# Ten fields picked for every tile ahead of the first products, gathers in groups of four, and two places for products and packed pairs in a DLRM tower

### What does this kernel compute?

```python
e = jnp.stack([tbl_0[ids[:, 0]], ..., tbl_25[ids[:, 25]]], axis=1)    # 512 x 26 x 128
combined = jnp.concatenate([dense[:, None, :], e], axis=1)            # 512 x 27 x 128
interactions = jnp.einsum('bfd,bgd->bfg', combined, combined)
iu, ju = jnp.triu_indices(27, k=1)
z = jnp.concatenate([dense, interactions[:, iu, ju]], axis=1)
h = jnp.concatenate([z, dense], axis=1)                               # 512 x 607
h = jnp.maximum(h @ W_top1 + b_top1, 0.0)                             # 607 x 512
h = jnp.maximum(h @ W_top2 + b_top2, 0.0)                             # 512 x 256
y = h @ W_top3                                                        # 256 x 1
```

### What was edited?

- Ten fields are picked instead of twelve (field 3 and 7 are left to gathers), each for all 512 samples, and all ten ahead of the first products, which wait for the last of them.
- Each tile has 16 gathers in four groups of four: 64 gathers in 16 groups. The ring has 16 places instead of 24, so a group's gathers wait for the turn of the same group of the tile before.
- The ids of the ten fields stay resident and come in four loads on SyncE's queue; the first one came from ScalarE's queue before.
- `z` and `packed` have two places, used by even and odd tiles. `z` of odd tiles lies on partitions 64 to 90.
- The products of tile 1 stand ahead of layer 1 of tile 0 in TensorE's order. Layer 2 has a place in `spare` instead of in `h1p`, so layer 1 waits for the Relu of the tile before, and not for the output.
- 45 warm-up transposes instead of 40, and 24 fill transposes, ahead of layer 1 of tile 2 only.

```diff
-RING = 24
-TABLES, IDS = 3, 6
-WARM_UP = 40
-FILL = [20, 16]
-BEFORE = 8
-PICKED_ALL, PICKED_3, PICKED_2 = [8, 17, 18, 20, 25], [6, 11, 13, 14], [2, 3, 7]
-PICKED = PICKED_ALL + PICKED_3 + PICKED_2
+RING = 16
+TABLES = 3
+WARM_UP = 45
+FILL = 24
+PICKED = [8, 17, 18, 20, 25, 6, 11, 13, 14, 2]
 NP = len(PICKED)
-FROM = [0] * len(PICKED_ALL) + [1] * len(PICKED_3) + [2] * len(PICKED_2)
 ACT_LOTS = [2] * NP
+ID_LOADS = [range(0, 1), range(1, 3), range(3, 6), range(6, NP)]
...
-GROUPS_OF = [cut(NL + 1 + picked_before(t), NV) + [LATE_GROUP] for t in range(TILES)]
-GROUPS = [(t, g) for t in range(TILES) for g in GROUPS_OF[t]]
-FIRST = [sum(len(GROUPS_OF[k]) for k in range(t)) for t in range(TILES + 1)]
+TILE_GROUPS = cut(NL + 1 + NP, NV) + [LATE_GROUP]
+NG = len(TILE_GROUPS)
+GROUPS = [(t, g) for t in range(TILES) for g in TILE_GROUPS]
...
-        idb = sb("idb", [128, IDS, BATCH], i16)
+        idb = sb("idb", [128, NP, BATCH], i16)
...
-        z = sb("z", [NV, COLS, TB])
-        packed = sb("packed", [128, CHUNKS, TB])
+        z = sb("z", [2 * Q + NV, COLS, TB])
+        packed = sb("packed", [128, 2, CHUNKS, TB])
...
-        h2p = h1p[:, 0:N2 // TB, :].rearrange("p a b -> p (a b)")
-        last_h2p = spare[:, 0:N2]
+        h2p = spare[:, 0:N2]
         last_h1p = [gram[0][:, a:a + 2, :].rearrange("p a b -> p (a b)") for a in (0, BATCH_K // 2)]
-        last_h1p += [turned[1][:, 0, :], h1p[:, 0, :]]
+        last_h1p += [turned[0][:, 0, :], h1p[:, 0, :]]
...
+            return next(k for k, fields in enumerate(ID_LOADS) if m in fields)
+        def z_of(t):
+            a = 2 * Q * (t % 2)
+            return z[a:a + NV, :, :]
...
+            def load_ids(k):
+                f = parts(ID_LOADS[k])
+                sp.dma_start(idb[:, f, :].rearrange("p f s -> p (f s)"),
+                             ids_by_field[:, f.start * BATCH:f.stop * BATCH].to_broadcast([128, len(ID_LOADS[k]) * BATCH])
+                             ).then_inc(idb_in[k], 16)
...
                 sp.wait_ge(z_dve, GRAMS * (t + 1))
                 sp.wait_ge(z_act, GRAMS * (t + 1))
-                if t > 0:
-                    sp.wait_ge(h1_done, t)
+                if t > 1:
+                    sp.wait_ge(h1_done, t - 1)
                 skip = NL if t == LAST else 0
                 for c, r, j0, j1 in BLOCKS:
-                    sp.dma_start(packed[r:r + block_rows(j0, j1), c, :],
-                                 z[j0 + 1 - skip:NV - skip, j0 - skip:j1 - skip, :]).then_inc(packed_in, 16)
+                    sp.dma_start(packed[r:r + block_rows(j0, j1), t % 2, c, :],
+                                 z_of(t)[j0 + 1 - skip:NV - skip, j0 - skip:j1 - skip, :]).then_inc(packed_in[t % 2], 16)
             sp.dma_start(idx[:, :, :], ids.rearrange("(t p) f -> p t f", p=TB)).then_inc(ids_in, 16)
+            load_ids(0)
             load_table(0)
-            load_ids(sp, 1)
+            load_ids(1)
             load_table(1)
-            load_ids(sp, 2)
             load_table(2)
-            load_ids(sp, 3)
-            load_ids(sp, 4)
+            sp.dma_start(dense[:, :, :], dense_t.rearrange("d (t s) -> d t s", t=TILES)).then_inc(dense_in, 16)
+            load_ids(2)
             load_table(3)
-            sp.dma_start(dense[:, :, :], dense_t.rearrange("d (t s) -> d t s", t=TILES)).then_inc(dense_in, 16)
-            load_ids(sp, 5)
-            for m in (4, 5, 6, 7):
+            load_ids(3)
+            for m in range(4, NP):
                 load_table(m)
-                load_ids(sp, m + 2)
             sp.dma_start(w1d[:, :, :], w1_dense.rearrange("(c p) n -> p c n", p=D)).then_inc(w1d_in, 16)
-            load_table(8)
             load_w1p(0)
             load_w1p(1)
-            load_ids(sp, 10)
-            load_ids(sp, 11)
-            load_table(9)
-            load_table(10)
-            move_blocks(0)
-            load_table(11)
             sp.dma_start(w2s[:, :, :], w2.rearrange("(c p) n -> p c n", p=128)).then_inc(small_in, 16)
             sp.dma_start(b2s[:, :], b2.to_broadcast([128, N2])).then_inc(small_in, 16)
             sp.dma_start(w3s[:, :], w3.to_broadcast([128, N2])).then_inc(small_in, 16)
+            move_blocks(0)
             for t in range(1, TILES):
                 move_blocks(t)
...
             def stay_warm(n):
                 for k in range(n):
-                    nc.tensor.transpose(spare[:, k % C1 * TB:(k % C1 + 1) * TB], ident[:, :], ident[:, :])
...
             def products(t, first=0):
                 rows_of = ROWS - first
-                pe.wait_ge(kept, picked_before(t))
                 if t == 0:
-                    pe.wait_ge(pads_zero, 3)
+                    pe.wait_ge(kept, NP)
+                    pe.wait_ge(pads_zero, 4)
                     pe.wait_ge(dense_spread, 1)
                 for n in range(GRAMS):
                     if t > 0:
                         pe.wait_ge(z_dve, GRAMS * (t - 1) + n + 1)
                         pe.wait_ge(z_act, GRAMS * (t - 1) + n + 1)
-                    elif n == 1:
-                        pe.wait_ge(kept, BEFORE)
...
             def layer1(t):
                 if t > 0:
-                    pe.wait_ge(h2_ready, t)
+                    pe.wait_ge(h1_act, t)
...
             def layer2(t):
                 if t == 0:
                     pe.wait_ge(small_in, 48)
+                else:
+                    pe.wait_ge(h2_ready, t)
...
-            pick(3)
-            turn(2)
-            pick(4)
-            turn(3)
-            pick(5)
-            turn(4)
-            pick(6)
-            turn(5)
-            pick(7)
-            copied(FIRST[1])
+            for m in range(2, NP):
+                if m <= 5:
+                    turn(m - 2)
+                if m == 7:
+                    turn(4)
+                if m == 9:
+                    turn(5)
+                pick(m)
+            copied(NG)
             products(0)
-            pick(8)
             turn(6)
-            pe.wait_ge(z_dve, GRAMS)
-            pe.wait_ge(z_act, GRAMS)
-            pick(9)
             turn(7)
-            pick(10)
+            copied(2 * NG)
+            products(1)
             layer1(0)
-            turn(8)
-            pick(11)
-            turn(9)
+            turn(2 * NG)
+            turn(2 * NG + 1)
             layer2(0)
-            turn(10)
-            copied(FIRST[2])
-            products(1)
-            pe.wait_ge(kept, NP)
-            stay_warm(FILL[0])
-            turn(11)
-            stay_warm(FILL[1])
-            turn(12)
             layer1(1)
-            turn(13)
+            turn(2 * NG + 2)
             layer2(1)
-            turn(14)
-            copied(FIRST[3])
+            turn(2 * NG + 3)
+            copied(3 * NG)
             products(2)
-            turn(15)
-            stay_warm(FILL[0])
-            turn(16)
-            stay_warm(FILL[1])
+            turn(3 * NG)
+            stay_warm(FILL)
+            turn(3 * NG + 1)
             layer1(2)
-            turn(17)
-            copied(FIRST[4] - 1)
+            turn(3 * NG + 2)
+            copied(4 * NG - 1)
             products(LAST, first=NL)
             layer2(2)
-            turn(18)
+            turn(4 * NG - 1)
             last_dense()
-            copied(FIRST[4])
+            copied(4 * NG)
             late_products()
             last_early()
             last_layers()
...
             def gram_copy(t, n):
-                if t > 0 and n == 0:
-                    dve.wait_ge(packed_in, 16 * MOVES * t)
-                    dve.wait_ge(late_act, t)
+                if t > 1 and n == 0:
+                    dve.wait_ge(packed_in[t % 2], 16 * MOVES * (t // 2))
+                    dve.wait_ge(late_act, t - 1)
                 dve.wait_ge(gram_done, t * GRAMS + n + 1)
                 z_copy(nc.vector.tensor_copy, t, n, 1)
...
+            for m in range(3, NP):
+                if m in (3, 5):
+                    group_copy(m - 3)
+                if m == 8:
+                    group_copy(4)
+                mark(m)
+                table_rest(m)
+            w1d_sum()
             gram_copy(0, 0)
             gram_copy(0, 1)
-            mark(9)
-            table_rest(9)
             group_copy(6)
-            w1d_sum()
-            mark(10)
-            table_rest(10)
-            group_copy(8)
-            mark(11)
-            table_rest(11)
-            output(0)
-            group_copy(10)
             gram_copy(1, 0)
             gram_copy(1, 1)
-            group_copy(12)
+            group_copy(2 * NG)
+            output(0)
+            group_copy(2 * NG + 2)
             output(1)
-            group_copy(14)
             gram_copy(2, 0)
             gram_copy(2, 1)
-            group_copy(16)
+            group_copy(3 * NG)
+            group_copy(3 * NG + 2)
             gram_copy(LAST, 0)
             gram_copy(LAST, 1)
             output(2)
-            group_copy(18)
             dve.wait_ge(gram_done, TILES * GRAMS + 1)
...
```

(137 more changed lines are left out.)

38 lines of the change are left out of this document (11 added, 27 removed).

### Where does the old version spend its time?

The page is one execution under the profiler, slowest core; times in us unless marked ns, Lnnn a source line. Parts: engine busy times, 40 slices in busy tenths (PEclk is TensorE's granted clock), DMA queues, the critical chain, the costliest instruction groups (busy, mean ns, idle before and its releaser), DMA issues.

```text
span 135.5 us, 2968 instructions
## 1 busy us (share of the span) xinstructions
PE 112.8 (83%) x1216; PEld 100.8 (74%) x1216; DVE 65.6 (48%) x141; ACT 62.9 (46%) x129; POOL 71.6 (53%) x74
## 2 busy tenths in 40 slices
PE   4979987999657998979676995698699298999991
PEld 4966775789447997879465994697599197998980
DVE  6769979798397479920844331000461000351411
ACT  5079979999935999508111270002055002320410
POOL 2378887777778778878787787777300000000000
PEclk9999999999999999999999999959999959999999
DMA  2999999999999922795111123211101100002000
GB/s 34 221 240 248 225 234 237 232 215 268 227 350 235 228 88 65 175 249 162 50 47 48 53 76 64 70 58 58 44 0 26 29 0 0 5 11 42 2 0 1
DMA packets 9208, 15.64 MB, mean 115 GB/s; under 512 B 2364, under 2 KB 6000, under 8 KB 9196
## 3 DMA queue, kind: packets, MB, share of 16 engines
q1 hardware_dynamic: 6940, 11.00, 33.6%
q0 software_dynamic: 2112, 4.33, 11.9%
q10 hardware_dynamic: 144, 0.13, 0.6%
HBM read 14.77 MB, written 0.00 MB: 109 GB/s over the span
## 4 chain that ended last, share of the span: by engine, by line
PE 41%; POOL 17%; DMA 15%; DVE 15%; issue 7%; SPq 2%; ACT 0%; DVEq 0%; ACTq 0%
POOL rows L322 17%; PE gram L387 11%; PE h1p L410 10%; DMA packed<-z 7%; DVE marks L559 5%; DMA rows<-in_tbl,idx 5%; PE h1p L436 4%; DMA idx<-in_ids 3%; DVE lo L565 3%; PE h1p L405 3%; PE gram L399 3%; SPq L268 2%; DVE z L541 2%; PE gram L344 2%; DVE vecT L535 2%
## 5 line engine op out<-in xcount | busy, mean ns | idle before, releaser
L322 POOL DMA_INDIRECT rows<-in_tbl,idx x66 | 70.7, 1072 | 23.8 <-issue 19.2
L559 DVE TENSOR_SCALAR marks<-idb,rowid 125x512 fp32r<-125x512 int16 (+2 forms) x78 | 28.0, 425 | 0.9 <-DMA idb<-in_ids_by_field 0.9
L541 DVE COPY z<-gram 27x416 f32<-27x416 f32 (+1 forms) x16 | 9.0, 564 | 22.2 <-PE gram L387 22.0
L387 PE MATMUL gram<-vecT 128*59 128x52 f32 (+1 forms) x512 | 15.1, 221 | 3.1 <-DVE vecT L535 2.3
L387 PEld LDWEIGHTS gram<-vecT 128*59 128x59 f32 (+1 forms) x512 | 14.7, 134 | 4.1 <-DVE vecT L535 2.8
L667 ACT CAST hi<-raw 125x1024 fp32r<-125x1024 f32 (+1 forms) x12 | 13.2, 1101 | 9.4 <-DMA raw<-in_tbl 9.3
L565 DVE TENSOR_TENSOR lo<-raw,hi 125x1024 fp32r<-125x1024 f32 (+1 forms) x12 | 15.5, 1291 | 2.6 <-ACT hi L667 2.6
L410 PE MATMUL h1p<-packed,w1p 123*128 123x128 f32 (+3 forms) x104 | 16.6, 310 | 0.0
L410 PEld LDWEIGHTS h1p<-packed,w1p 123*128 123x128 f32 (+3 forms) x104 | 15.5, 227 | 0.0
L541 ACT COPY z<-gram 27x416 f32<-27x416 f32 (+1 forms) x16 | 7.8, 487 | 14.7 <-PE gram L387 14.6
L535 DVE COPY vecT<-turned 128x512 f32<-128x512 f32 (+1 forms) x10 | 6.3, 635 | 16.3 <-PE turned L355 16.3
(11 more groups left out here) (54 smaller groups left out, 118.8 us busy)
## 6 DMA issues: line engine op xcount, KB each, us to landing
raw<-in_tbl SPq DMA_DIRECT2D x9, 480.0 KB
raw<-in_tbl SPq DMA_DIRECT2D x3, 600.0 KB
rows<-in_tbl,idx POOLq DMA_INDIRECT x66, 5.3
w1p<-in_w_packed SPq DMA_DIRECT2D x2, 512.0 KB, 8.7
idb<-in_ids_by_field SPq DMA_DIRECT2D x4, 128.0 KB, 8.0
w1d<-in_w_dense SPq DMA_DIRECT2D x1, 512.0 KB, 6.8
w2s<-in_W_top SPq DMA_DIRECT2D x1, 512.0 KB, 6.5
idb<-in_ids_by_field SPq DMA_DIRECT2D x4, 96.0 KB, 8.1
```

The source lines that it names most:

```text
L322: pool.indirect_dma_start(rows[:, place(t, v), :], None, tables[f][:, :], bass.IndirectOffsetOnAxis(ap=idx[:, t, f:f + 1], axis=0)).then_i ...
L387: last = nc.tensor.matmul(gram[n][s * Q:s * Q + rows_of, k, 0:SIDE * (COLS - first)], few.rearrange("p s v -> p (s v)")[:, first:ROWS], fe ...
L541: return copy(z[0:NV - skip, 0:cols, a:a + BATCH_K], gram[n][s * Q:s * Q + NV - skip, :, s % SIDE * cols:(s % SIDE + 1) * cols] .rearrange ...
L559: nc.vector.tensor_scalar(onehot(m)[:, c, :], idb[0:SHARE, m % IDS, samples(m)], rowid[0:SHARE, row_at(m) + c:row_at(m) + c + 1], None, Al ...
```

### How fast was the old version?

| | us |
|---|---|
| median of 3 runs | 138.44 (137.85 to 140.84) |
| profiled execution, its own time | 137.28 |
| its span in the profile | 135.5 |
| TensorE busy / weight loads | 112.8 / 100.8 |
| VectorE busy / ScalarE busy | 65.6 / 62.9 |
| GpSimd busy | 71.6 |

### What was predicted before the run?

Bound by TensorE's picks, fed by table loads, ScalarE and VectorE, until the first products, then by each tile's turn of products, copies, move and layer 1. Gains of 10 and some 2 us: 138.4 - 12 = 126.5 us, range 122 to 133.

### What happened to the run time?

Faster: a run takes 9.1% less time than it did.

| | before | after |
|---|---|---|
| median | 139.23 us of 10 runs (135.38 to 144.15) | 124.72 us of 10 runs (122.89 to 125.38) |
| ratio, 95% interval | 1 | 0.909 (0.896 to 0.922) |
| profiled execution / its span | 137.28 / 135.5 | 126.24 / 124.4 |
| TensorE busy in the span | 112.8 | 105.9 |
| TensorE idle in the span | 22.7 | 18.5 |

The kernel is 9% faster. The ratio compares only the fast runs of each kernel, those within 1.5% of its fastest; by the two medians the time fell by 10%. The profiled execution of after is not among the ten. In a second profile of the unchanged kernel the span was 122.7 us, and the median of 4 runs 124.74 us.

The account below looks back on a forecast made before the run.

Parts of the forecast that it names:

- Picks ahead of the first products: TensorE before the first products: ten picks and six turns, 51 us, plus 3, 1 and 1 us; first products about 56 us.
- The size of a pick: On TensorE: a full-width pick takes 1.9 us for each of two halves, 3.9 us in all.
- Products of tile 1: On TensorE after tile 0's products: only two turns, the copies and 3.9 us of products; start about 64 us against 74.35.
- The step that failed: Between tiles 0 and 1: 10 us gained because two picks and their waits are gone.
- The second place for `z` and `packed`: Two places let tile 0's move (4.8 us and issue) run under tile 1's products: some 2 us more before tile 2's products.
- 3 us for gathers: Before the first products: groups of four gathers mature later than groups of three, adding 3 us for the first four turns.
- Tiles 2 and 3: Third and fourth tiles keep their order; the rest shifts by about 12 us at the late products, before at 122.58.
- GpSimd: 64 gathers instead of 66, at 1.07 us and some 0.3 us issue; ends near 96 us, last use near 105.
- The rival: Ring of 16 stalls GpSimd on late turns; last groups land 14 us too late, kernel takes 141 us; slower 0.05.

### Why was the prediction right, and where its account was not?

The forecast was 126.5 us in a range of 122 to 133; measured were 124.72. The main cause of the gain is that four picks and TensorE's wait for the moves of packed rows are gone from the stretch between tiles 0 and 1, because the products of tile 1 now stand in the move that the picks had covered: from the first products to layer 1 of tile 1 it was 41.2 us before and is 20.4 us now, for 10.6 us more ahead of the first products. With layer 1 of tile 0 put back ahead of them, and all else of the change left in, the kernel took 138.6 us, as much as the kernel before on the same chip within its spread (median 141.2, 136.0 to 145.0).

- **Picks ahead of the first products.** Ten picks were forecast to move these products from 44.75 to about 56 us; they started at 55.38. The size of a pick was right (two halves of 1.9 us). That the total was met is in part luck: the gathers started 2.6 us earlier than before, which the prediction had not seen. It comes from the first broadcast-id load, which left ScalarE's queue; put back there, it moved the first products to 57.95 and the time to 127.45 us, with 4.1 us of waits for gathers where 3 us were forecast, and 2.5 us lost at the low clock, which was forecast nowhere. So the sum of picks and waits was about 2 us too small, and the early ids hid it.
- **Products of tile 1.** Forecast about 64 us, measured 62.40. The count of what now stands between the two products, two turns, the copies and the products of tile 0, was right: 8 us forecast, 7.0 measured. The step that failed is the reason given for the gain. The prediction put down 10 us to two picks and their waits being gone, and only some 2 us to the overlap of the move. In fact four picks, some 17 us with their waits, and both layers of tile 0 left that stretch. Without the overlap TensorE waited 6.96 us for tile 0's rows, and the products of tile 1 started at 74.45, as before (74.35). Picks moved ahead of the first products lengthen the way to them by 10.6 us, and take away the work that stood in tile 0's move; only the new order makes that pay. The new order is worth 13.9 us in this kernel, in which nothing else covers the move.
- **What those 13.9 us are.** Two effects beyond the bare move were missing from the prediction. With the old order put back, TensorE ran layer 1 after its waits at a granted clock of 0.63 and 0.71, in 7.1 and 6.3 us instead of 4.5. And the Relu stood behind ScalarE's copies, a wait of 2.2 us. With the waits filled by transposes and the Relu moved, layer 1 took 4.5 us both times, at a granted clock of 1.00, and the kernel 133.6 us. The Trainium skill, in "TensorE: Matmul & The Clock Gate", Part 1, says that the array's default state is throttled and that activity releases the throttle; the two runs agree in that the clock came back while TensorE was at work, in the fill of the one (at about 64.5 us) and in layer 1 itself of the other (between 72 and 73 us).
- **The second place for `z` and `packed`.** The prediction tied the overlap to it. With one place and the new order the kernel took 129.8 us, 5.0 us more (6.4 by the lowest times): 2.8 are the later move of tile 1, 1.5 the lower clock of the layer 1 behind it. The move of tile 0 still ran under the products of tile 1, and TensorE waited 1.1 us for it. The second place matters less than the order.
- **Two fields fewer.** With twelve fields picked for all tiles the time was 129.55 us: two picks of 4.55 us cost 4.8 us in all (5.6 by the lowest times), since eight gathers fewer gave part of it back. The prediction had TensorE alone bound that stretch, with 3 us for gathers. The two profiles of the kernel after have 2.2 us of waits with one half-pick at 3.66 instead of 2.1 us, and 3.2 us of waits with no such half-pick.
- **Tiles 2 and 3.** "Keep their order, the rest is shifted" held: 12.2 us earlier at the products of tile 2, 11.2 at the late products, against 12 forecast. The microsecond between was lost in that profile alone, most of it in a longer move of tile 2 (5.2 us, before 4.5): in the second profile both are 12.8 us earlier.
- **GpSimd.** Forecast to end near 96 us, it ended at 96.2, the same as before the change. The figure was met by two differences that about cancel: it began 2.6 us earlier, and its 64 gathers took 1.16 us each against 1.07 before. The rival, the ring of 16 stalling it on late turns, did not come about: a turn released it five times, each after 0.30 us, which is what it sits idle between any two gathers, and TensorE waited for no gather after the fourth group in either profile. With twelve fields picked for all tiles one turn did hold it, for 4.0 us, and no gather came late for it.

TensorE's account of the 11.1 us of span: 4.2 us less idle, and 6.9 us less busy, of which 5.8 are fill transposes that were there to bridge a wait (72 before, 24 after). The busy share rose only from 83% to 85%, and does not show what changed.

What stays open: the worth of the picks' new place by itself. Without the new order everything else came to 2.6 us less than before by the medians and 0.5 us more by the lowest times, which is inside the spread of the kernel before. Nor was the new order tried alone, with the picks left where they were; there the wait that it could take away, with the fill in it, is 7.3 us, so the 13.9 us are not its share of the whole gain. Layer 2's own place in `spare` was not tested either; the trace leaves it little, as VectorE had read layer 2's result of tile 0 by 75.57 us and layer 1 of tile 1 starts at 75.74.

### What carries over to other kernels?

When a transfer between two stages has been covered by unrelated work, moving that work uncovers it; look for the next tile's independent stage to put in its place, and price both moves together. Count fill work as waiting when a profile is read: it makes a stalled engine look busy. And price a wait of TensorE with the lower clock behind it: here two waits of 7.0 and 2.0 us, the second close behind one of 2.2 us, cost another 4.4 us in the layer 1 that followed each.

### What did the runs show of the hardware?

- A small load was slowed by a load beside it. The 52 KB of ids, issued first of all on SyncE's queue, landed 2.08 to 2.25 us after issue when the 128 KB broadcast load stood behind it on the same queue, issued 0.5 us later, and 4.68 and 4.79 us when that load was issued on ScalarE's queue at the same time, 0.74 us. The Trainium skill, in "DMA: Bandwidth & Descriptors", Queues, rings and completion order, says that both queues feed the same engines and that each engine takes turns between the queues that have work. That agrees with these two groups of numbers; that the turns are the mechanism, and not the half microsecond, no run here shows.
- The clock did not answer alike to like waits: after an idle time of 2.15 us the products of tile 1 took 5.32 us in both profiles of the kernel after, and after the same 2.15 us 3.83 us, at a granted clock of 1.00 throughout, in the kernel with one place.
- Behind a wait the clock can fall while TensorE is already at work again. With 58 fill transposes behind 2.20 us of idleness it was granted in full in the wait and for the first 0.65 us of the fill, then half until about 64.5 us, then in full; the 58 took 8.2 us, where 24 took 2.78 us straight behind the products. In the kernel after the same is seen at the products of tile 1: full clock in the wait, 0.89 in the first 0.6 us, 0.50 from 63 to 66 us, full clock from 67 us. In the wait of 6.96 us the clock fell in the wait itself (0.58 from 62 to 64 us, 0.50 from 64 us on), and layer 1 began at half.
